# Attention scores of two heads side by side, each in half of TensorE's rows

## The chip, the cores and the metric

The kernel runs on one core of one Trainium2 chip. The metric is the device time of one execution in microseconds. The median of three runs before the change is 1058.26 us (1051.83 to 1059.3).

## The reference

One transformer layer on `x` of 32 sequences, 256 tokens each, width 128, all in float32. First `x = x + attention(layernorm(x))` with 16 heads of depth 8:

```python
q = _split_heads(x @ wq, B, S)      # (32, 16, 256, 8); k and v alike
scores = jnp.einsum('bhqd,bhkd->bhqk', q, k) / jnp.sqrt(jnp.float32(DEPTH))
weights = jax.nn.softmax(scores, axis=-1)
attn = jnp.einsum('bhqk,bhkd->bhqd', weights, v)
return concat @ wo + bo
```

Then `x = x + moe(layernorm(x))`: a router takes the two best of 8 experts for each of the 8192 tokens, each expert is a two-layer MLP (128 to 512 to 128) with a squared ReLU, and a shared MLP of the same form is added for all tokens.

## The kernel before, in words

The attention part is a software pipeline over the 32 sequences ("batches"). Step t works on several of them at once: layernorm of batch t+3, projection of q and k for t+2, of v for t+1, the scores of t, the transposed scores and exponentials of t-2, the end of their products with v, normalisation and output projection for t-3, the second layernorm and the router for t-4. Each engine runs its own program, written out by hand, as 16 head slots h = 0..15 per step; semaphores tie the engines together. Nothing reorders the work: each engine executes in the order written.

**Scores with split operands.** q and k in float32 are split into three bfloat16 parts. The parts of q and k go out to DRAM (`q_parts`, `k_parts`) and come back as rows of two stacks in SBUF, `q_stack` (inside the tile `place`) and `k_stack`: all 9 products of the three parts, depth 8 each, make 72 rows (`KR`), filled with zeros up to 96 (`KS`). One matmul over 96 rows then gives a head's scores for 128 queries (`scores`, L691, into `ps_s`, three banks by `S_BANK`). VectorE takes the negated row maximum of both halves (`row_max`, L1042). These maxima, split into three parts again, transposed (`maxT`, L700) and copied (`mT`), become three further rows of `q_stack` against ones in `k_stack`, so that the transposed scores (`scoresT`, L709, 99 rows, into `ps_st`, two banks) come out with the maximum already subtracted. ScalarE takes the exponential (`exp`, L880, into `probs`), and `pv` (L720) multiplies with v: four heads in four column groups of the array, two visits per four heads.

**What orders TensorE.** In slot h come the other work of the slot, then `scores(t, h)`, `scoresT(t - 2, h)`, then a `pv` visit in slots 1, 2, 5, 6, 9, 10, 13 and 14. The other work: transposition of the normalised rows (`xnT_use`, slot 0), `project_v` (L680, slot 3), `oT` (L734, end of slot 4), `maxT` (slot 5), `xn2T_use` (L742, slot 7), `concT_use` (L750, slot 8), `project_o` (L757, slot 10), `route` (L768, end of slot 10), `project_qk` (L672 and L673, slot 12). `scores(t, h)` waits for the row maximum that last read its bank; `scoresT(c, h)` waits until exponential h-2 is done, so that one bank is computed while ScalarE reads the other.

**ScalarE** has in its slots, besides the exponential: copies out of PSUM in slots 0, 3 (two: `v_copy` L872 and `o_copy` L887), 5, 7, 8, 11 (two) and 12 (`q_hi`), ahead of the exponential of the slot, and two after it in slots 9 and 14 (`qk_mid`, L926). **VectorE** has `stats_in` (slot 10), `residual` and two small ones (11), `stats_out` (12) and `qk_left` (L1037, slot 13) ahead of the row maximum of the slot. In steps with routing, small operations of the router stand in further slots.

**SyncE's queue** issues nearly all transfers in program order. At the start it loads x and the weights, then fills the spare rows of both stacks from a constant tile (`filler`: L417 and L420, 12 transfers), loads the shared weights and enters the steps: for each batch, one store of the q parts (L502), three of the k parts (L505), three loads of the q stack (L484), one of the k stack (L487), and one for the maxima (L495). The fills precede the first store of parts (L502) in the queue.

After the attention, the shared MLP and the 39 tiles of the experts run; the change doesn't touch them.

Of the kernel before, what the change touches and what calls it, by code (L numbers as in the profile page):

```python
# [12 lines left out]
P = 128  # L13
TILE = 512
PRE = 8
EPS = 1e-5
U = 4
# [113 lines left out]
def attention_and_shared(nc, x, wq, wk, wv, wo, bo, router_w, shared_fc, shared_proj, slot_rows, table, ident,  # L131
# [10 lines left out]
    KR = PARTS * PARTS * DH  # L142
    KS = 96
    KM = KS + PARTS
# [20 lines left out]
    STORED = 16 * (1 + PARTS)  # L165
    STACKED = 16 * (PARTS + 1)

    with ExitStack() as ctx:
# [23 lines left out]
        q_stack = expert_buffers.place[0:KM, :].bitcast(BF16).rearrange("p (n h t) -> p n h t", n=U, h=H)  # L192
        k_stack = sb("k_stack", [KM, U, H, S], BF16)
        filler = sb("filler", [P, 2, P], BF16)
# [6 lines left out]
        m_parts = sb("m_parts", [P, QB, P // H, H], BF16)  # L201
        m_rest = sb("m_rest", [P, QB, H])
# [60 lines left out]
        q_dram = nc.dram_tensor("q_parts", (2, PARTS, DH, H, S), BF16, kind="Internal").ap()  # L263
        xn2_rows = nc.dram_tensor("xn2_rows", (B * S, D), F32, kind="Internal").ap()
        k_dram = nc.dram_tensor("k_parts", (2, PARTS, PARTS, DH, H, S), BF16, kind="Internal").ap()
# [97 lines left out]

        x_rows = x.rearrange("b s d -> (b s) d")
# [41 lines left out]
        def _(sp):  # L406
# [48 lines left out]
            def step(t):  # L455
# [35 lines left out]
                b = t - 1  # L491
                if b.on:

                    wait(sp, shared_free, shared_after(t, "mT"))
                    sp.dma_start(q_stack[KS:KM, b.mod(U), :, :], mT[:, :]).then_inc(m_stacked[b.mod(2)], 16)  # L495
                b = t + 2
                if b.on:


                    wait(sp, qk_lo_ready, b.times(1, 1))  # L500
                    part = qk_parts[:, b.mod(2), :, :, :]
                    sp.dma_start(q_dram[b.mod(2)].rearrange("i d h t -> (d h) i t"),  # L502
                                 part[:, :, 0, :]).then_inc(parts_stored[b.mod(2)], 16)
                    for i in range(PARTS):
                        sp.dma_start(k_dram[b.mod(2), :, i].rearrange("j d h t -> (d h) j t"),  # L505
                                     part[:, :, 1, :]).then_inc(parts_stored[b.mod(2)], 16)
# [45 lines left out]
        def _(pool):  # L552
# [5 lines left out]
            pool.memset(filler[:, 0, :], 0.0).then_inc(consts_ready, 1)  # L558
            pool.memset(filler[:, 1, :], 1.0).then_inc(consts_ready, 1)
# [94 lines left out]
        def _(pe):  # L654
            pe.wait_ge(consts_ready, 5)
# [28 lines left out]
            def scores(b, h):  # L684
                if h == 0:
                    if b.i is None and b.c == 0:
                        pe.wait_ge(rows_filled, 16 * 3 * U)
                    wait(pe, stacked[b.mod(2)], b.turn(2, STACKED, STACKED))
                wait(pe, max_done, b.times(H, h + 1 - S_AGO[h]))
                for q in range(QB):  # L690
                    last = pe.matmul(ps_s[S_BANK[h]][:, q, :], q_stack[0:KS, b.mod(U), h, q * P:(q + 1) * P],  # L691
                                     k_stack[0:KS, b.mod(U), h, :], start=True, stop=True, skip_group_check=True)
                last.then_inc(scores_done, 1)

            def maxT(t):
# [3 lines left out]
                for q in range(QB):  # L699
                    last = pe.transpose(ps_shared_bf[:, q * P:(q + 1) * P],  # L700
                                        m_parts[:, q, :, :].rearrange("p i h -> p (i h)"), ident_bf[:, :])
                last.then_inc(mT_done, 1)

            def scoresT(b, h):
# [3 lines left out]
                for k in range(QB):  # L708
                    last = pe.matmul(ps_st[h % 2][:, k, :], k_stack[0:KM, b.mod(U), h, k * P:(k + 1) * P],  # L709
                                     q_stack[0:KM, b.mod(U), h, :], start=True, stop=True, skip_group_check=True)  # L710
                last.then_inc(scoresT_done, 1)
# [76 lines left out]
            def step(t):  # L788
                l, a, m, c, e, f = t + 2, t + 1, t - 1, t - 2, t - 3, t - 4
                for h in range(H):  # L790
# [14 lines left out]
                    if t.on:  # L805
# [838 lines left out]
```

## Time and profile before

| | us |
|---|---|
| median of three runs | 1058.26 |
| the profiled execution | 1053.55 |
| span of its core | 1051.8 |

The span is the time from the first to the last instruction of the core; the execution's own time has 1.75 us around it. Of the span, 0 to 38 us pass before the first scores; about 520 us go by in the steps in which scores and transposed scores run together; then the last steps, the shared MLP and the experts.

The profile names engines PE (TensorE's matmuls), PEld (its weight loads), DVE (VectorE), ACT (ScalarE), POOL (GpSimd) and SP or SPq (SyncE and its queue). A matmul's duration in the rows contains its way through the array: two matmuls of 256 columns that start 0.11 us apart are listed together as 0.38 us. What one costs the queue of TensorE is read from the distance of starts. "Idle before" is in square brackets, with what ended it.

### The profile page before, as it was taken

The page shows a single profiled execution, that of the slowest core. Times are in us where ns is not written, and L with a number is a line of the kernel's source. Part 1 is how long each engine was busy: PE and PEld are TensorE (multiplying, and loading weights), DVE is VectorE, ACT ScalarE, POOL GpSimd, SP SyncE. Part 2 cuts the span into 40 slices and gives each one's busy share as a digit, 9 for nine tenths or more (in the row PEclk, how much of TensorE's full clock was granted, in tenths as well). Part 3 has the DMA queues.
Part 4 walks back from the last instruction along what each step waited for, and adds up shares of the span by engine and source line. Part 5 has one row for each costly group of instructions (what it writes and reads, how often), then busy time and mean ns, then how long its engine had stood idle before and what let it go on. Part 6 is the DMA issues. An engine that isn't in the chain of part 4 may idle for free. (4 is left out here: it accounts for less than half of the span.)

```text
span 1051.8 us, 24736 instructions
## 1 busy us (share of the span) xinstructions
PE 945.3 (90%) x7696; PEld 677.5 (64%) x7696; DVE 730.3 (69%) x1830; ACT 605.9 (58%) x1228; POOL 514.5 (49%) x690
## 2 busy tenths in 40 slices
PE   2499999999999999999998965969999999999993
PEld 1256665655555556565554445858999999899983
DVE  1588889888888788888886423326777777777571
ACT  1147777777777767777775853734544455444440
POOL 3213433354656564555553565502555555555586
PEclk9869999999999999999998987988999999999997
DMA  6666565656676766666654224843555555554397
GB/s 138 161 150 162 133 175 145 169 159 175 171 181 164 188 167 164 166 185 168 180 151 124 67 76 134 185 130 92 158 157 148 148 150 158 154 152 138 98 316 247
DMA packets 185932, 165.21 MB, mean 157 GB/s; under 512 B 21964, under 2 KB 171596, under 8 KB 181260
## 3 DMA queue, kind: packets, MB, share of 16 engines
q1 hardware_dynamic: 176780, 145.64, 52.1%
q0 software_dynamic: 9088, 18.76, 5.4%
q8 instruction: 35, 0.57, 0.2%
q14 instruction: 29, 0.24, 0.1%
HBM read 100.89 MB, written 60.99 MB: 154 GB/s over the span
## 5 line engine op out<-in xcount | busy, mean ns | idle before, releaser
L1042 DVE TENSOR_REDUCE neg_max<-ps_s 128x2 f32<-128x512 f32 x512 | 344.3, 686 | 93.8 <-PE ps_s L691 87.4
L880 ACT ACTIVATE probs<-ps_st 128x512 f32<-128x512 f32 x512 | 292.6, 599 | 93.3 <-PE ps_st L709 87.7
L691 PE MATMUL ps_s<-k_stack,place 96*128 96x256 bf16 x1024 | 203.4, 283 | 25.1 <-DMA k_stack<-k_parts 18.9
L1424 POOL DMA_INDIRECT pair_rows<-y_e,marks x156 | 150.7, 966 | 138.7 <-DVE y_e L1554 102.8
L1513 ACT ACTIVATE hid_e<-relu_e 128x512 f32<-128x512 f32 x188 | 113.4, 628 | 171.5 <-DVE relu_e L1566 170.4
L709 PE MATMUL ps_st<-place,k_stack 99*128 99x256 bf16 x1024 | 197.3, 275 | 5.2 <-DMA place<-mT 2.5
L720 PE MATMUL ps_o<-probs,v_aug 128*32 128x256 f32 x2048 | 165.2, 395 | 0.7 <-ACT probs L880 0.7
L691 PEld LDWEIGHTS ps_s<-k_stack,place 96*128 96x128 bf16 x1024 | 87.0, 102 | 101.5 <-DVE neg_max L1042 50.3
L609 POOL DMA_INDIRECT slot_rows<-leaving,choice_row x128 | 126.5, 988 | 48.8 <-issue 36.0
L1473 PE MATMUL ps_ye<-place,hid_e 128*128 128x128 f32 x1248 | 145.7, 275 | 0.0
L1473 PEld LDWEIGHTS ps_ye<-place,hid_e 128*128 128x128 f32 x1248 | 142.7, 192 | 0.2
L1566 DVE TENSOR_SCALAR relu_e<-ps_he 128x512 f32<-128x512 f32 x188 | 122.1, 686 | 21.4 <-PE ps_he L1462 12.0
L1462 PE MATMUL ps_he<-xT_parts,fc_parts 128*128 128x512 f32 x468 | 121.9, 411 | 4.7 <-DVE fc_parts L1531 2.9
L586 POOL TENSOR_TENSOR rstd<-mv,eps_sb 128x2 f32<-128x2 f32 x64 | 12.5, 195 | 212.9 <-DVE mv L1023 209.7
L709 PEld LDWEIGHTS ps_st<-place,k_stack 99*128 99x128 bf16 x1024 | 97.3, 98 | 29.1 <-ACT probs L880 7.1
L1462 PEld LDWEIGHTS ps_he<-xT_parts,fc_parts 128*128 128x128 f32 x468 | 87.8, 194 | 26.1 <-issue 4.3
L634 POOL TENSOR_TENSOR qk_parts<-qk_rest,qk_parts 128x512 bf16<-128x512 f32 x32 | 37.0, 1156 | 88.1 <-ACT qk_parts L926 88.1
L720 PEld LDWEIGHTS ps_o<-probs,v_aug 128*32 128x32 f32 x2048 | 40.6, 108 | 55.2 <-issue 45.3
L1531 DVE TENSOR_TENSOR fc_parts<-place,fc_parts 128x512 fp32r<-128x512 f32 x39 | 27.2, 697 | 52.5 <-ACT fc_parts L1500 52.5
L1554 DVE TENSOR_SCALAR y_e<-ps_ye,marks 128x128 f32<-128x128 f32 x156 | 43.9, 344 | 15.0 <-PE ps_ye L1473 14.9
L590 POOL TENSOR_TENSOR rstd<-rstd,minus_half 128x2 f32<-128x2 f32 x64 | 45.0, 704 | 0.0
L843 PE MATMUL ps_s<-chunk_parts,sfc_parts 128*128 128x512 f32 x96 | 31.7, 480 | 13.3 <-DVE chunk_parts L1189 11.7
(153 smaller groups left out, 1199.1 us busy)
## 6 DMA issues: line engine op xcount, KB each, us to landing
k_parts<-qk_parts SPq DMA_DIRECT2D x96, 192.0 KB
place<-q_parts SPq DMA_DIRECT2D x96, 192.0 KB
k_stack<-k_parts SPq DMA_DIRECT2D x32, 576.0 KB
place<-slot_rows SPq DMA_DIRECT2D x39, 260.0 KB, 3.0
place<-in_w_fc SPq DMA_DIRECT2D x39, 256.0 KB
place<-in_w_proj SPq DMA_DIRECT2D x39, 256.0 KB, 3.1
leaving<-xn_rows SPq DMA_DIRECT2D x64, 128.0 KB
parts_in<-pair_rows SPq DMA_DIRECT2D x32, 256.0 KB, 4.3
```

Of the source, the lines that this page charges most:

```text
L590: pool.tensor_tensor(rs[:, :], rs[:, :], minus_half[:, :], ALU.pow).then_inc(chain, 1)
L609: pool.indirect_dma_start(out=slot_rows, out_offset=bass.IndirectOffsetOnAxis(choice_row[:, r, at:at + 1], 0), in_=leaving[:, b.mod(U), q, ...
L691: last = pe.matmul(ps_s[S_BANK[h]][:, q, :], q_stack[0:KS, b.mod(U), h, q * P:(q + 1) * P], k_stack[0:KS, b.mod(U), h, :], start=True, sto ...
L709: last = pe.matmul(ps_st[h % 2][:, k, :], k_stack[0:KM, b.mod(U), h, k * P:(k + 1) * P], q_stack[0:KM, b.mod(U), h, :], start=True, stop=T ...
L720: last = pe.matmul(ps_o[32 * j:32 * j + 32, 0:S], v_aug[:, b.mod(U), k, 4 * g + j, second:second + 2, :].rearrange("p a c -> p (a c)"), pr ...
L880: act.activation(probs[:, h % 8, :, :], ps_st[h % 2][:, :, :], ACT.Exp, scale=SCALE).then_inc(exp_done, 1)
L1042: dve.tensor_reduce(neg_max[:, b.mod(2), :, h], ps_s[S_BANK[h]][:, :, :], AX.X, ALU.max, negate=True).then_inc(max_done, 1)
L1424: pool.indirect_dma_start(out=pair_rows, out_offset=bass.IndirectOffsetOnAxis(marks[:, b.mod(V), q, 1:2].bitcast(I32), 0), in_=y[:, b.mod( ...
L1462: last = pe.matmul(ps_h[f][:, :], weights, xT_parts[:, b.mod(V), x, :], start=n == 0, stop=n == len(PRODUCTS) - 1)
L1473: last = pe.matmul(ps_y[b.mod(V)][:, q, :], hid[:, b.mod(V), f, q * P:(q + 1) * P], proj_sb[:, f, :] if shared(b) else proj[:, b.mod(V), f ...
L1513: act.activation(hid[:, b.mod(V), f, :], relu[:, f % 2, :], ACT.Square).then_inc(hid_done, 1)
L1566: dve.tensor_scalar(relu[:, f % 2, :], ps_h[f][:, :], 0.0, None, ALU.max).then_inc(relu_done, 1)
```

## The change

Three things change together.

1. Only 6 of the 9 products of parts are kept (`PAIRS`), so a head needs 48 rows (51 with the maxima). No zero rows are left.
2. Two heads share the stacks: even heads lie in rows 0 to 50, odd heads in rows 64 to 114. A matmul of one head uses half of the array's rows. At even slots TensorE issues the scores of heads h and h+1 alternately (`scores`, now four matmuls), at odd slots the transposed scores of two heads (`scoresT`). Each pair waits once, for what its later head needs: `scores_free(t, h, h + 1)` and `scoresT_free(c, h - 1, h)`.
3. The transfers follow: per batch three stores of q parts, three of k parts, four loads of 48 rows, two for the maxima; at the start two fills in place of twelve.

```diff
+    PAIRS = ((0, 0), (1, 0), (2, 0), (0, 1), (1, 1), (0, 2))
+    HALF = P // 2
+    HH = H // 2
+    KR = len(PAIRS) * DH
+    KM = KR + PARTS
...
-            sp.wait_ge(consts_ready, 5)
-            for n in range(U):
-                for stack in (q_stack, k_stack):
-                    sp.dma_start(stack[KR:KS, n, :, :].rearrange("p h t -> p (h t)"),
-                                 filler[:, 0:1, :].broadcast_to([P, (KS - KR) * H * S // P // P, P])
-                                 ).then_inc(rows_filled, 16)
-                sp.dma_start(k_stack[KS:KM, n, :, :].rearrange("p h t -> p (h t)"),
-                             filler[0:96, 1:2, :].broadcast_to([96, PARTS * H * S // P // 96, P])
+            sp.wait_ge(consts_ready, 4)
+            for a in range(2):
+                sp.dma_start(k_stack[a * HALF + KR:a * HALF + KM, :, :, :].rearrange("p n h t -> p (n h t)"),
+                             filler[0:96, 0:1, :].broadcast_to([96, PARTS * U * HH * S // P // 96, P])
                              ).then_inc(rows_filled, 16)
...
-                    for j in range(PARTS):
-                        at = j * PARTS * DH
-                        sp.dma_start(q_stack[at:at + PARTS * DH, b.mod(U), :, :],
-                                     q_dram[b.mod(2)].rearrange("i d h t -> (i d) h t")
-                                     ).then_inc(stacked[b.mod(2)], 16)
-                    sp.dma_start(k_stack[0:KR, b.mod(U), :, :],
-                                 k_dram[b.mod(2)].rearrange("j i d h t -> (j i d) h t")
-                                 ).then_inc(stacked[b.mod(2)], 16)
+                    for a in range(2):
+                        for stack, kept in ((q_stack, q_dram), (k_stack, k_dram)):
+                            sp.dma_start(stack[a * HALF:a * HALF + KR, b.mod(U), :, :],
+                                         kept[b.mod(2), :, :, a * HH:(a + 1) * HH, :].rearrange("n d h t -> (n d) h t")
+                                         ).then_inc(stacked[b.mod(2)], 16)
...
-            def scores(b, h):
+            def scores_free(b, h, upto):
                 if h == 0:
-                    if b.i is None and b.c == 0:
-                        pe.wait_ge(rows_filled, 16 * 3 * U)
                     wait(pe, stacked[b.mod(2)], b.turn(2, STACKED, STACKED))
-                wait(pe, max_done, b.times(H, h + 1 - S_AGO[h]))
-                for q in range(QB):
-                    last = pe.matmul(ps_s[S_BANK[h]][:, q, :], q_stack[0:KS, b.mod(U), h, q * P:(q + 1) * P],
-                                     k_stack[0:KS, b.mod(U), h, :], start=True, stop=True, skip_group_check=True)
-                last.then_inc(scores_done, 1)
+                wait(pe, max_done, b.times(H, upto + 1 - S_AGO[upto]))
+
+            def scores(b, h, q):
+                rows = slice(h % 2 * HALF, h % 2 * HALF + KR)
+                done = pe.matmul(ps_s[S_BANK[h]][:, q, :], q_stack[rows, b.mod(U), h // 2, q * P:(q + 1) * P],
+                                 k_stack[rows, b.mod(U), h // 2, :], start=True, stop=True, skip_group_check=True)
+                if q == QB - 1:
+                    done.then_inc(scores_done, 1)
...
+            def scoresT_free(b, h, upto):
                 if h == 0:
-                    wait(pe, m_stacked[b.mod(2)], b.turn(2, 16, 16))
-                wait(pe, exp_done, b.times(H, h - 1))
...
+                wait(pe, exp_done, b.times(H, upto - 1))
...
-                    if t.on:
-                        scores(t, h)
-                    if c.on:
-                        scoresT(c, h)
+                    if h % 2 == 0 and t.on:
+                        scores_free(t, h, h + 1)
+                        for q in range(QB):
+                            scores(t, h, q)
+                            scores(t, h + 1, q)
+                    if h % 2 == 1 and c.on:
+                        scoresT_free(c, h - 1, h)
+                        for k in range(QB):
+                            scoresT(c, h - 1, k)
+                            scoresT(c, h, k)
```

TensorE in a full step, slots 6 and 7, before. L691 are scores, L709 transposed scores, L720 a `pv` visit, L742 `xn2T_use`.

```order
L691 MATMUL ps_s<-k_stack,place 128x256 [waits max_done]
L691 MATMUL ps_s<-k_stack,place 128x256
L709 MATMUL ps_st<-place,k_stack 128x256 [waits exp_done]
L709 MATMUL ps_st<-place,k_stack 128x256
L720 MATMUL ps_o<-probs,v_aug 32x256 [waits exp_done]
L720 MATMUL ps_o<-probs,v_aug 32x256 x3
L742 MATMUL ps_shared<-ident,xn 128x128 [waits xn2_ready,shared_free]
L742 MATMUL ps_shared<-ident,xn 128x128
L691 MATMUL ps_s<-k_stack,place 128x256 [waits max_done]
L691 MATMUL ps_s<-k_stack,place 128x256
L709 MATMUL ps_st<-place,k_stack 128x256 [waits exp_done]
L709 MATMUL ps_st<-place,k_stack 128x256
```

The same slots after (L696 scores, L720 transposed scores, L732 `pv`, L754 `xn2T_use`):

```order
L696 MATMUL ps_s<-k_stack,place 128x256 [waits max_done]
L696 MATMUL ps_s<-k_stack,place 128x256 x3
L732 MATMUL ps_o<-probs,v_aug 32x256 [waits exp_done]
L732 MATMUL ps_o<-probs,v_aug 32x256 x3
L754 MATMUL ps_shared<-ident,xn 128x128 [waits xn2_ready,shared_free]
L754 MATMUL ps_shared<-ident,xn 128x128
L720 MATMUL ps_st<-place,k_stack 128x256 [waits exp_done]
L720 MATMUL ps_st<-place,k_stack 128x256 x3
```

Both heads' scores have moved into slot 6 and both transposed scores into slot 7, behind the `pv` visit and the transposition.

TensorE in slots 12 to 15 after (L677 and L678 are `project_qk`); before, each slot had its own L691 pair and L709 pair, as above:

```order
L677 MATMUL ps_turn<-xnT,wq_sb 128x256 [waits conc_ready,shared_free]
L678 MATMUL ps_turn<-xnT,wk_sb 128x256
L696 MATMUL ps_s<-k_stack,place 128x256 [waits max_done]
L696 MATMUL ps_s<-k_stack,place 128x256 x3
L720 MATMUL ps_st<-place,k_stack 128x256 [waits exp_done]
L720 MATMUL ps_st<-place,k_stack 128x256 x3
L732 MATMUL ps_o<-probs,v_aug 32x256 [waits o_ready,exp_done]
L732 MATMUL ps_o<-probs,v_aug 32x256 x3
L696 MATMUL ps_s<-k_stack,place 128x256 [waits max_done]
```

The last of these, the scores of heads 14 and 15, waits for the row maxima of heads 12 and 13, since head 15 takes the bank of head 13.

## Rows read from the trace of the kernel before

**Rows 1.** The page: busy time of TensorE, its granted clock in 40 slices.

```profile
PE 945.3 (90%) x7696; PEld 677.5 (64%) x7696; DVE 730.3 (69%) x1830; ACT 605.9 (58%) x1228; POOL 514.5 (49%) x690
PEclk9869999999999999999998987988999999999997
```

**Rows 2.** Busy time by stretch: all steps with both score kinds; one clean step.

```profile
core 0: us, PE busy (x) PEld busy (x) DVE busy (x) ACT busy (x) POOL busy (x), PEclk, DMA share, GB/s
62.19:582.64 520.45, 501.06 (x4721) 301.33 (x4721) 435.35 (x1118) 374.38 (x806) 247.36 (x387) 0.98 0.62 163
144.13:160.63 16.50, 16.47 (x158) 10.08 (x157) 13.94 (x33) 12.52 (x28) 6.00 (x11) 1.00 0.59 153
```

**Rows 3.** Timeline of TensorE in the clean step: start us, us, engine, line.

```profile
147.09 0.71 PE L680 MATMUL ps_shared<-wv_sb,xnT 128*128 128x128 f32 x4
147.63 0.38 PE L691 MATMUL ps_s<-k_stack,place 96*128 96x256 bf16 x2
...
148.55 0.66 PE L734 MATMUL ps_turn<-ident,o_sb 128*128 128x128 f32 x4
...
149.15 0.38 PE L691 MATMUL ps_s<-k_stack,place 96*128 96x256 bf16 x2
...
150.26 0.39 PE L691 MATMUL ps_s<-k_stack,place 96*128 96x256 bf16 x2
...
150.49 0.38 PE L709 MATMUL ps_st<-place,k_stack 99*128 99x256 bf16 x2
...
150.80 0.64 PE L720 MATMUL ps_o<-probs,v_aug 128*32 128x256 f32 x8
...
151.37 0.44 PE L742 MATMUL ps_shared<-ident,xn 128*128 128x128 f32 x2
...
151.64 0.38 PE L691 MATMUL ps_s<-k_stack,place 96*128 96x256 bf16 x2
...
156.66 0.60 PE L672 MATMUL ps_turn<-xnT,wq_sb 128*128 128x256 f32 x2
...
157.52 0.38 PE L691 MATMUL ps_s<-k_stack,place 96*128 96x256 bf16 x2
```

**Rows 4.** Timeline of ScalarE in the same step.

```profile
147.83 0.38 ACT L872 ACTIVATE v_aug<-ps_shared 128x256 f32<-128x256 f32 x1 [0.61 <-PE ps_shared L680]
148.12 0.38 ACT L887 ACTIVATE o_sb<-ps_o 128x256 f32<-128x256 f32 x1
148.38 1.09 ACT L880 ACTIVATE probs<-ps_st 128x512 f32<-128x512 f32 x2
...
150.91 0.60 ACT L880 ACTIVATE probs<-ps_st 128x512 f32<-128x512 f32 x1 [0.52 <-PE ps_st L709]
```

**Rows 5.** Timeline in the last steps, where transposed scores wait for the exponential.

```profile
583.06 1.68 ACT L880 ACTIVATE probs<-ps_st 128x512 f32<-128x512 f32 x3 [0.52 <-PE ps_st L709]
583.72 0.39 PE L709 MATMUL ps_st<-place,k_stack 99*128 99x256 bf16 x2 [0.47 <-ACT probs L880]
```

**Rows 6.** Timeline of VectorE: row maxima back to back, and `qk_left`.

```profile
53.34 4.27 DVE L1042 TENSOR_REDUCE neg_max<-ps_s 128x2 f32<-128x512 f32 x7
...
158.62 0.68 DVE L1037 TENSOR_TENSOR qk_rest<-ps_turn,qk_parts 128x512 f32<-128x512 f32 x1
```

**Rows 7.** Timeline of TensorE's weight loads: eight bfloat16 loads in a row.

```profile
402.43 0.27 PEld L784 LDWEIGHTS ps_o<-chosen,ones_bf 128*128 128x128 bf16 x8
```

**Rows 8.** Timeline of the start: low parts of batch 0, last fill, first store, first scores.

```profile
14.72 1.16 POOL L634 TENSOR_TENSOR qk_parts<-qk_rest,qk_parts 128x512 bf16<-128x512 f32 x1 [3.20 <-ACT qk_parts L926]
...
18.70 1.46 SPq L420 DMA_DIRECT2D k_stack<-filler  x1
...
22.31 0.48 SPq L502 DMA_DIRECT2D q_parts<-qk_parts  x1
...
37.99 1.44 PE L691 MATMUL ps_s<-k_stack,place 96*128 96x256 bf16 x6 [7.50 <-DMA k_stack<-k_parts]
```

**Rows 9.** All waits of the scores for the k stack (total, times, longest); the longest in a step.

```profile
PE ps_s L691 <- DMA k_stack<-k_parts: 18.9, 10, 7.5
...
565.75 0.61 PE L691 MATMUL ps_s<-k_stack,place 96*128 96x256 bf16 x2 [3.81 <-DMA k_stack<-k_parts]
```

More of the change, by code:

```diff
@@ L14 @@
 TILE = 512
+STACK_COLUMNS = 4704
 PRE = 8
@@ L164, in attention_and_shared @@
     CHUNKS = PRE
-    STORED = 16 * (1 + PARTS)
-    STACKED = 16 * (PARTS + 1)
+    STORED = 16 * 6
+    STACKED = 16 * 4
     with ExitStack() as ctx:
@@ L200, in attention_and_shared @@
         neg_max = sb("neg_max", [P, 2, QB, H])
-        m_parts = sb("m_parts", [P, QB, P // H, H], BF16)
-        m_rest = sb("m_rest", [P, QB, H])
+        m_parts = sb("m_parts", [P, QB, P], BF16)
+        m_split = m_parts[:, :, 0:PARTS * H].rearrange("p q (a i j) -> p q a i j", a=2, i=PARTS)
+        m_rest = sb("m_rest", [P, QB, 2, HH])
         mT = sb("mT", [PARTS * H, S], BF16)
@@ L362, in attention_and_shared, with other @@
         S_AGO = [next(n for n in range(1, H) if S_BANK[h - n] == S_BANK[h]) for h in range(H)]
+        def other(h):
+            return h + 1 - 2 * (h % 2)
         x_rows = x.rearrange("b s d -> (b s) d")
@@ L494, in step @@
                     wait(sp, shared_free, shared_after(t, "mT"))
-                    sp.dma_start(q_stack[KS:KM, b.mod(U), :, :], mT[:, :]).then_inc(m_stacked[b.mod(2)], 16)
+                    for a in range(2):
+                        sp.dma_start(q_stack[a * HALF + KR:a * HALF + KM, b.mod(U), :, :],
+                                     mT[a * PARTS * HH:(a + 1) * PARTS * HH, :]).then_inc(m_stacked[b.mod(2)], 16)
                 b = t + 2
@@ L501, in step @@
                     part = qk_parts[:, b.mod(2), :, :, :]
[L502 to L506, printed above, removed]
+                    q_rows = q_dram[b.mod(2)].rearrange("n d h t -> (d h) n t")
+                    k_rows = k_dram[b.mod(2)].rearrange("n d h t -> (d h) n t")
+                    for rows, first, count in ((q_rows, 0, 3), (q_rows, 3, 2), (q_rows, 5, 1)):
+                        sp.dma_start(rows[:, first:first + count, :],
+                                     part[:, 0:count, 0, :]).then_inc(parts_stored[b.mod(2)], 16)
+                    for first, step, last in ((0, 3, 1), (1, 3, 1), (2, 3, 2)):
+                        sp.dma_start(k_rows[:, first:first + step + 1:step, :],
+                                     part[:, 0:last + 1:last, 1, :]).then_inc(parts_stored[b.mod(2)], 16)
             steps(sp, step)
@@ L654, in _ @@
         def _(pe):
-            pe.wait_ge(consts_ready, 5)
+            pe.wait_ge(consts_ready, 4)
             pe.wait_ge(consts_loaded, 16 * 6)
@@ L700, in maxT, with scoresT @@
                     last = pe.transpose(ps_shared_bf[:, q * P:(q + 1) * P],
-                                        m_parts[:, q, :, :].rearrange("p i h -> p (i h)"), ident_bf[:, :])
+                                        m_parts[:, q, :], ident_bf[:, :])
                 last.then_inc(mT_done, 1)
-            def scoresT(b, h):
+            def scoresT_free(b, h, upto):
                 if h == 0:
-                    wait(pe, m_stacked[b.mod(2)], b.turn(2, 16, 16))
-                wait(pe, exp_done, b.times(H, h - 1))
[L708 to L711, printed above, removed]
+                    if b.i is None and b.c == 0:
+                        pe.wait_ge(rows_filled, 16 * 2)
+                    wait(pe, m_stacked[b.mod(2)], b.turn(2, 32, 32))
+                wait(pe, exp_done, b.times(H, upto - 1))
+            def scoresT(b, h, k):
+                g = other(h)
+                rows = slice(g % 2 * HALF, g % 2 * HALF + KM)
+                done = pe.matmul(ps_st[h % 2][:, k, :], k_stack[rows, b.mod(U), g // 2, k * P:(k + 1) * P],
+                                 q_stack[rows, b.mod(U), g // 2, :], start=True, stop=True, skip_group_check=True)
+                if k == QB - 1:
+                    done.then_inc(scoresT_done, 1)
             def pv(b, n, k):
@@ L879, in exp @@
                     wait(act, pv_done, b.times(G, h // 4 - 1))
-                act.activation(probs[:, h % 8, :, :], ps_st[h % 2][:, :, :], ACT.Exp,
+                act.activation(probs[:, other(h) % 8, :, :], ps_st[h % 2][:, :, :], ACT.Exp,
                                scale=SCALE).then_inc(exp_done, 1)
@@ L930, in mT_copy @@
                 wait(act, mT_done, b.times(1, 1))
-                wait(act, m_stacked[(b - 1).mod(2)], (b - 1).turn(2, 16, 16))
+                wait(act, m_stacked[(b - 1).mod(2)], (b - 1).turn(2, 32, 32))
                 act.activation(mT[:, :], ps_shared_bf[0:PARTS * H, 0:S], ACT.Copy).then_inc(shared_free, 1)
@@ L1046, in split_max @@
                 b = t - 1
-                nm = neg_max[:, b.mod(2), :, :]
+                nm = neg_max[:, b.mod(2), :, :].rearrange("p q (j a) -> p q a j", a=2)
                 if part == 0:
@@ L1612, in by_depth @@
     def by_depth(w):
-        return w.reshape(d, heads, -1).transpose(0, 2, 1).reshape(w.shape)
+        return w.reshape(d, heads // 2, 2, -1).transpose(0, 3, 2, 1).reshape(w.shape)
     paired = [8 * g + 4 * second + j for g in range(heads // 8) for j in range(4) for second in range(2)]
```

28 lines of the change are left out of this document (12 added, 16 removed).

## The prediction, made before the changed kernel ran

> **What bounds the kernel now.** The page first: TensorE is busy 90% of the span and has its full clock in nearly all slices [rows 1]. Busy matmuls include their way through the array, so this alone proves nothing. The stretches come next: from 62.19 to 582.64 us 30 steps run with both kinds of scores, 17.35 us each on average, and a clean one takes 16.50 us [rows 2]. VectorE is busy 13.94 us of those and ScalarE 12.52, so neither sets the step. The timeline of the clean step shows TensorE going from one piece of work to the next without a gap [rows 3]. What each piece costs is the distance of starts:
>
> - Two scores matmuls 0.23 us (150.26 to 150.49). Two transposed scores and the way into a `pv` visit 0.31 (to 150.80), so the way in costs about 0.09. A `pv` visit until the next work 0.57 (to 151.37).
> - `xn2T_use` 0.27 (to 151.64), and I take the same for `xnT_use` and `concT_use`, which are also two transpositions. `project_v` 0.54 (147.09 to 147.63), also taken for `project_o` and `route`. `oT` and `maxT` together 0.60 (148.55 to 149.15). `project_qk` 0.86 (156.66 to 157.52) [rows 3].
>
> So TensorE's own work is the step today, with slack in ScalarE and VectorE.
>
> **What the change does to TensorE's work.** A pair is four matmuls, two at a time if the halves of the array work side by side. No row shows row halves, but the column groups of `pv` bound it: eight matmuls of 256 float32 columns finish in 0.64 us where the two of `project_qk`'s first product take 0.60 [rows 3]. The other bound is one after another, 0.46 us. I take side by side, 0.24 us: bfloat16 weight loads don't stand against it, eight go by in 0.27 us [rows 7]. There are 16 pair visits per step, each 0.22 us shorter: -3.5 us. Against that, half-row work now borders on full-row work at 12 more places. A change of the array's form costs 0.09 us into a `pv` visit [rows 3]; I take 0.1 for each, with zero as the lower bound: +1.2 us. TensorE's work falls from 16.5 to about 14.2 us per step. For the switch of form the Trainium skill (TensorEngine Tiling (Array Packing), Key Properties) says that changing the tiling mode drains TensorE; the visits to `pv` agree. If a form of rows drained nothing, the step below would be 0.5 us shorter.
>
> **What it does to the waits.** A transposed pair waits until both exponentials of the pair before are done, and both banks are then empty. ScalarE stands from there until the new results arrive. That is a chain of its own: 0.42 us from the pair's start to the first exponential (150.49 to 150.91, today for two matmuls in turn, the same for two rounds side by side), two exponentials 1.09 (the first 0.50 until the second starts), and 0.06 from the end of an exponential (583.06 + 1.68 - 1.09 = 583.65) to TensorE's start (583.72) [rows 4, 5]. Copies that stand between the two exponentials of a pair lengthen it: `v_copy` 0.29, `o_copy` 0.26 (147.83, 148.12, 148.38) [rows 4]; I take 0.26 for other 256-column copies and 0.50 for `qk_mid`. From one transposed pair to the next, whichever is longer:
>
> - 0/1 to 2/3: TensorE. Pair 0.24, 0.09 + 0.57, pair 0.24, 0.09 + 0.57, `project_v` 0.54, 0.1: **2.44**.
> - to 4/5: exponential 2, `v_copy` and `o_copy` end 0.42 + 0.50 + 0.29 + 0.38 = 1.59 after the pair; only then `oT` and `maxT` 0.60, plus 0.15: **2.34**. TensorE's own work here is 1.2.
> - to 6/7: TensorE, with `xn2T_use`: **2.17**.
> - to 8/9: exponential 6 and `xn2T`'s copy end at 1.30, then 0.05, `concT_use` 0.27, 0.1, pair 0.24: **1.96**.
> - to 10/11: TensorE, two `pv` visits, `project_o` and `route`: **3.08**.
> - to 12/13: ScalarE. 0.42 + 0.50, two copies 0.40, 0.60, 0.06: **1.98**.
> - to 14/15: VectorE. Scores 12/13 start 0.7 before transposed pair 12/13. Their maxima with `qk_left` between are three operations of 0.60 to 0.68, so 0.42 + 1.92 + 0.06 later scores 14/15 may start, since they need both maxima; then pair 0.24, `pv` 0.66, and up to 0.1 because `q_hi` is late: **2.7** [rows 6].
> - to 0/1 of the next step: ScalarE, `qk_mid` between two exponentials: **2.08**.
>
> The sum is 18.75, against 16.50 in the clean step. About 4.5 us of it TensorE waits. Today it has no such waits, since each head frees its own bank.
>
> **The sum.** Real steps average 0.85 us above the clean one. Part of that are waits for the k stack, 18.9 us of which 7.5 lie before the first scores, so 11.4/30 = 0.38 a step [rows 2, 8, 9]. Loads of both stacks fall from 1152 to 768 KB a batch, so I let these waits go. Of the rest (steps with router operations, scattering) I keep 0.3. A step is then 19.05 us: 30 x (19.05 - 17.35) = **+51 us**. More transfers on SyncE's queue (two stores, one for the maxima, some 0.4 us each) are covered by its gaps in each step; if not, they would delay loads that are needed a step later.
>
> **Start**: the last fill issues at 18.70 and the first store at 22.31, though the low parts were ready at 14.72 + 1.16 = 15.88. With two fills left the store goes at about 16: -6.4. From store to first scores it takes 15.7 us; a third less to load gives some 1.5 more: **-8 us** together [rows 8]. **Last steps and first two**: transposed pairs without scores have the ScalarE chain, about +1 us in two steps, and the first two steps lose some 0.5 each by the coarser wait: **+3 us**. The rest of the program has the same work: 0.
>
> 1053.55 (the profiled execution) + 51 - 8 + 3 = 1099.6: I forecast **1100 us**. The profiled execution is 4.7 us below the median of the runs, within their spread of 7.5. With 0.7 us of error in the step either way, this case spans 1080 to 1122. Chance 0.50.
>
> **Rivals.**
>
> - **Waits cost little; TensorE's work decides.** This is the other side: faster. If the waits add under 1.7 us to the 14.2, the change wins. With none that matter the step is 14.2 + 0.3 = 14.5, or ScalarE's chain summed alone (0.42 + 1.09 + 0.06 times 8, with 2.2 us of copies between) near 14.8: 30 x (15.1 - 17.35) = -68, and -8: about 978. For it: TensorE is what is full today. Against: the four places above where something else is last, each read from rows. Chance 0.14.
> - **Half of that.** Waits priced twice too high, step 17.0 to 17.8: 1043 to 1072. Chance 0.12, half of it within 1%.
> - **The halves don't run side by side** (the change doesn't do what it says). Each pair visit takes 0.46: +0.22 twice in the intervals to 2/3, 6/7 and 10/11, once to 8/9 and 14/15, 1.76 us a step: 1100 + 53 = 1153. For it: no row shows two row halves. Against: `pv`'s column groups. Chance 0.11.
> - **The clock falls.** After the wait of 3.81 us two matmuls took 0.61 us where they had 0.38 [rows 3, 9]. The changed step has four stretches in which TensorE stands about 1 us, most of them between heads 12 and 1. If the lower level is granted there in half of the steps, a dense interval of 2.4 us grows by 2: 1100 + 30 = 1130; in all of them 1160. The Trainium skill (TensorE: Matmul & The Clock Gate, Part 1) describes the half-rate level as the default that activity releases; the wait above agrees. Chance 0.13.
>
> **Range and chances.** From 1060, which takes in half of the second rival, to 1152, which leaves out the first rival, the slowest end of the clock and about half of the serial case. A measurement of this kernel can tell about 1% from no change. Faster by more than that 0.16, within 1% 0.07, slower 0.77.
>
> **What would show it.** In the changed profile: first scores near 30 us; steps of about 19 us; starts of the two heads' matmuls almost together; ScalarE idle about 0.45 us before every first exponential of a pair, released by the transposed scores; TensorE waiting for `o_sb`, for the exponential and, before scores 14/15, for the row maximum; waits for the k stack nearly gone. Wrong would be steps under 17 us, which means that the waits overlap; matmul starts 0.11 us apart within a pair; or a granted clock of clearly under 0.98 from 60 to 600 us.

## The result, and the profile after

The changed kernel takes 1126.32 us (median of four runs, 1121.86 to 1133.34) against 1055.05 for the kernel before on the same chips: ratio 1.0685, interval 1.0597 to 1.0772. It is slower, as forecast; the forecast was 1100 us with a range from 1060 to 1152. The profiled execution has a span of 1119.9 us, 68.1 more than before. Times are medians of all runs of a kernel; the ratios leave out runs that are over 1.5% above its fastest, which is one run of all below (1266.09 us of s_single).

The page of the changed kernel, first the busy time and then the granted clock in 40 slices:

```profile
PE 910.9 (81%) x7696; PEld 582.4 (52%) x7696; DVE 738.2 (66%) x1830; ACT 589.6 (53%) x1228; POOL 514.7 (46%) x689
PEclk8569889899999999889999965797999999999997
```

TensorE is busy 81% where it was 90% [rows 1]. Less work and more time together mean waiting. The clock line has more slices below 9 than before.

Busy time of the changed kernel in four stretches (from xnT's transposition in step 2 to that in step 29; a clean step; the step before it; from `oT` of step 31 to the shared MLP), columns as in rows 2:

```profile
54.73:585.73 531.00, 421.81 (x4256) 188.62 (x4254) 399.78 (x1019) 324.22 (x729) 224.73 (x355) 0.93 0.51 126
134.49:153.21 18.72, 14.64 (x159) 6.73 (x157) 13.94 (x33) 12.08 (x27) 6.00 (x11) 1.00 0.47 115
111.92:134.49 22.57, 18.70 (x159) 7.93 (x157) 14.11 (x33) 12.08 (x27) 6.00 (x11) 0.77 0.39 95
627.07:691.98 64.91, 46.73 (x391) 21.62 (x391) 22.03 (x76) 33.08 (x75) 27.54 (x40) 0.67 0.18 56
```

The first and the last of these stretches in the kernel before:

```profile
62.19:527.59 465.40, 451.46 (x4255) 272.74 (x4255) 394.55 (x1017) 338.88 (x731) 224.69 (x355) 0.99 0.63 167
571.50:621.30 49.80, 40.66 (x392) 21.26 (x391) 22.42 (x77) 34.00 (x75) 24.59 (x36) 0.94 0.19 61
```

So the 68.1 us come together: the start up to step 2 is 7.5 us shorter (54.73 against 62.19), 27 steps take 65.6 more (19.67 us each against 17.24), the two and a half steps to `oT` of step 31 take 2.6 less (41.3 against 43.9, where the wait of 3.81 us stood), the last steps take 15.1 more (64.91 against 49.80), and the rest 2.6 less. A clean step has 18.72 us against 16.50 [rows 2]. In the step of 22.57 us the same 159 matmuls run, but the granted clock is 0.77: part of the step is at 1.2 GHz, the rest at 2.4. VectorE and ScalarE have the same work in both steps, so the 3.85 us between them are TensorE's. Five of the 27 steps are of this kind. Three more are lower in part: the first of the 27 has 21.00 us at a granted clock of 0.57, and two have 20.1 and 20.2 us at 0.92.

The timeline of TensorE in the clean step, each transposed pair (L720) and what it waited for:

```profile
136.34 0.39 PE L720 MATMUL ps_st<-place,k_stack 51*128 51x256 bf16 x4 [0.81 <-ACT probs L898]
...
138.77 0.39 PE L720 MATMUL ps_st<-place,k_stack 51*128 51x256 bf16 x4
...
140.40 0.66 PE L746 MATMUL ps_turn<-ident,o_sb 128*128 128x128 f32 x4 [1.01 <-ACT o_sb L905]
...
141.10 0.39 PE L720 MATMUL ps_st<-place,k_stack 51*128 51x256 bf16 x4
...
143.26 0.39 PE L720 MATMUL ps_st<-place,k_stack 51*128 51x256 bf16 x4
...
144.61 0.44 PE L762 MATMUL ps_shared<-ident,conc 128*128 128x128 f32 x2 [0.96 <-ACT xn2T L912]
...
145.21 0.38 PE L720 MATMUL ps_st<-place,k_stack 51*128 51x256 bf16 x4
...
148.17 0.39 PE L720 MATMUL ps_st<-place,k_stack 51*128 51x256 bf16 x4
...
150.09 0.39 PE L720 MATMUL ps_st<-place,k_stack 51*128 51x256 bf16 x4
...
151.99 0.39 PE L696 MATMUL ps_s<-k_stack,place 48*128 48x256 bf16 x4 [0.94 <-DVE neg_max L1060]
...
152.89 0.39 PE L720 MATMUL ps_st<-place,k_stack 51*128 51x256 bf16 x4
...
155.06 0.61 PE L720 MATMUL ps_st<-place,k_stack 51*128 51x256 bf16 x4 [0.81 <-ACT probs L898]
```

Two things are to be seen. Four matmuls of a pair are through in 0.39 us, as long as two of them took before [rows 3]: the halves run side by side. By the distance of starts, a pair and the way to the next work take 0.32 us (152.89 to 153.21), where two matmuls and the way into `pv` took 0.31. And four waits of 0.8 to 1.0 us stand in every step, 3.7 us together: for `o_sb`, for `xn2T`, for the row maxima ahead of scores 14/15 and for the exponentials ahead of transposed pair 0/1. In the last row the same four matmuls take 0.61 us: the clock has fallen again, 1.85 us into the next step, behind three waits of 0.94, 0.21 and 0.81 us (the second is not shown). The two longest waits of the step, for `o_sb` and `xn2T`, have no fall behind them.

ScalarE's side of one such wait, the same step:

```profile
139.20 0.60 ACT L898 ACTIVATE probs<-ps_st 128x512 f32<-128x512 f32 x1 [1.36 <-PE ps_st L720]
139.69 0.38 ACT L890 ACTIVATE v_aug<-ps_shared 128x256 f32<-128x256 f32 x1
139.96 0.39 ACT L905 ACTIVATE o_sb<-ps_o 128x256 f32<-128x256 f32 x1
140.22 0.62 ACT L898 ACTIVATE probs<-ps_st 128x512 f32<-128x512 f32 x1
```

ScalarE had nothing for 1.36 us, then has the exponential and both copies at once, while TensorE waits for the second copy until 140.40.

### The profile page after: what moved, and what is told of

Same layout as the page of the kernel before. It is cut to its first block and busy times, and to the rows that moved or that the text cites. A ratio compares the mean times of both kernels' runs of the same rounds, so it can differ in the third digit from the quotient of the medians.

```text
span 1119.9 us, 24665 instructions
## 1 busy us (share of the span) xinstructions
PE 910.9 (81%) x7696; PEld 582.4 (52%) x7696; DVE 738.2 (66%) x1830; ACT 589.6 (53%) x1228; POOL 514.7 (46%) x689
## 5 line engine op out<-in xcount | busy, mean ns | idle before, releaser
L732 PE MATMUL ps_o<-probs,v_aug 128*32 128x256 f32 x2048 | 179.3, 428 | 1.2 <-ACT probs L898 1.2
L696 PE MATMUL ps_s<-k_stack,place 48*128 48x256 bf16 x1024 | 109.0, 294 | 53.7 <-DVE neg_max L1060 43.8
L720 PE MATMUL ps_st<-place,k_stack 51*128 51x256 bf16 x1024 | 107.7, 291 | 37.3 <-ACT probs L898 34.2
L696 PEld LDWEIGHTS ps_s<-k_stack,place 48*128 48x128 bf16 x1024 | 33.6, 97 | 132.2 <-DVE neg_max L1060 85.6
L720 PEld LDWEIGHTS ps_st<-place,k_stack 51*128 51x128 bf16 x1024 | 33.1, 96 | 88.8 <-issue 47.1
L732 PEld LDWEIGHTS ps_o<-probs,v_aug 128*32 128x32 f32 x2048 | 43.3, 114 | 63.6 <-issue 43.1
L1572 DVE TENSOR_SCALAR y_e<-ps_ye,marks 128x128 f32<-128x128 f32 x156 | 43.9, 344 | 14.5 <-PE ps_ye L1491 14.4
L746 PE MATMUL ps_turn<-ident,o_sb 128*128 128x128 f32 x128 | 24.6, 323 | 30.6 <-ACT o_sb L905 30.6
```

Of the source, the lines that this page charges most:

```text
L696: done = pe.matmul(ps_s[S_BANK[h]][:, q, :], q_stack[rows, b.mod(U), h // 2, q * P:(q + 1) * P], k_stack[rows, b.mod(U), h // 2, :], start ...
L720: done = pe.matmul(ps_st[h % 2][:, k, :], k_stack[rows, b.mod(U), g // 2, k * P:(k + 1) * P], q_stack[rows, b.mod(U), g // 2, :], start=Tr ...
L732: last = pe.matmul(ps_o[32 * j:32 * j + 32, 0:S], v_aug[:, b.mod(U), k, 4 * g + j, second:second + 2, :].rearrange("p a c -> p (a c)"), pr ...
```

## The experiments

Every kernel was timed beside the kernel before; the ratios are to it. Where an edit is one of the two issue loops in slot h, the diffs are against the changed kernel.

**One pairing at a time.** Three kernels give the pairs up, for the transposed scores, for the scores, and for both. Everything else of the change stays: 48 rows, two halves, smaller transfers, short start.

```diff
 t_single, both_single:
-                    if h % 2 == 1 and c.on:
-                        scoresT_free(c, h - 1, h)
-                        for k in range(QB):
-                            scoresT(c, h - 1, k)
-                            scoresT(c, h, k)
+                    if c.on:
+                        scoresT_free(c, h, h)
+                        for k in range(QB):
+                            scoresT(c, h, k)
 s_single, both_single:
-                    if h % 2 == 0 and t.on:
-                        scores_free(t, h, h + 1)
-                        for q in range(QB):
-                            scores(t, h, q)
-                            scores(t, h + 1, q)
+                    if t.on:
+                        scores_free(t, h, h)
+                        for q in range(QB):
+                            scores(t, h, q)
```

> The changed kernel with the transposed scores back at one head per slot, each waiting for its own bank; the scores stay in pairs. Theory of the waits: ScalarE's chain goes, and TensorE's work is 14.2 + 1.8 us for transposed scores in turn, with VectorE's wait ahead of scores 14/15 left; steps of 16.3 to 17 us against 18.7 in the changed kernel, the granted clock of the steps stays full; about 1045 us. Rival (half-row matmuls and changes of form cost the time, not the waits): above 1100.

> The changed kernel with the scores back at one head per slot; the transposed scores stay in pairs. Theory of the waits: ScalarE's chain stays, TensorE's intervals get 0.2 us longer, only the wait ahead of scores 14/15 shrinks: clean steps of 18 to 18.6 us, 1090 to 1115. Rival (VectorE's wait matters most): below 1070.

> The changed kernel with both kinds of scores back at one head per slot; 48 rows, two halves, the smaller transfers and the short start stay. Theory: no waits for pairs; TensorE's 16.5 us plus about 1.2 for changes of form, less what scores and transposed scores of a slot gain by lying in different halves: steps of 16 to 17.5, start 7 us earlier, no waits for the k stack: 1015 to 1055. Rival (changes of form cost much more than 0.1 us): above 1070.

Measured: t_single 1110.82 us (ratio 1.0532, 1.0479 to 1.0586), s_single 1235.34 (1.1694, 1.163 to 1.1758), both_single 1004.21 (0.9527, 0.9473 to 0.9582). Steps of the three, columns as in rows 2. t_single, a clean step and one with a fall of the clock:

```profile
128.69:145.67 16.98, 15.37 (x158) 7.74 (x157) 13.21 (x33) 12.44 (x28) 5.99 (x11) 1.00 0.55 126
252.73:272.70 19.97, 18.52 (x174) 9.23 (x173) 15.70 (x43) 12.70 (x29) 9.94 (x15) 0.83 0.54 135
```

s_single, likewise:

```profile
92.42:111.32 18.90, 15.71 (x157) 7.61 (x156) 14.41 (x33) 12.07 (x27) 5.98 (x11) 1.00 0.51 113
111.32:140.80 29.48, 26.48 (x158) 11.31 (x157) 15.01 (x34) 12.19 (x27) 5.99 (x11) 0.53 0.29 73
```

both_single, a clean step:

```profile
97.58:112.83 15.25, 14.57 (x159) 6.93 (x157) 13.43 (x33) 12.43 (x28) 5.99 (x11) 1.00 0.62 141
```

In clean steps both_single has 15.25 us, t_single (pairs of scores) 16.98, s_single (pairs of transposed scores) 18.90, and the changed kernel 18.72. The pair of transposed scores is what costs most, 3.65 us a step; with it, the pair of scores costs nothing more. These differences are not waits alone, since the three kernels also differ in what can lie side by side. Step less busy time of TensorE is 0.68, 1.61, 3.19 and 4.08 us in that order, so by this measure 2.5 of the 3.65 us are standing and 1.1 are longer work (busy 14.57 against 15.71 us).

Two of the expectations missed in time: t_single was to take 1045 and took 1111, s_single 1090 to 1115 and took 1235. The clean steps are near where they were to be (17.0; s_single 18.9, 0.3 above its range), and the lower clock takes far more of the time. In t_single ten of the 27 steps have it, about every second one from 250 us on, and its last steps, as a whole at 1.2 GHz, take 73.2 us where they took 49.8 before:

```profile
602.38:675.56 73.18, 64.52 (x390) 25.92 (x389) 22.16 (x76) 35.18 (x75) 26.07 (x38) 0.50 0.14 45
```

In s_single whole runs of steps take 28.3 to 29.9 us at a granted clock of about 0.53. The clock was a theory of its own that these two had not reckoned with, so it was tested next. Less waiting does not go with fewer falls here: t_single stands 1.61 us in a clean step and the changed kernel 4.08, and t_single has more steps with a fall. Why stays open.

both_single is faster than the kernel before and the changed one, and faster than its expectation of 1015 to 1055; its clean step is shorter than forecast too (16 to 17.5). Its profiled span is 49.4 us shorter than before. Of these 9.5 are the start, 33.3 the 27 steps (432.1 us against 465.4), and 7.6 the two and a half steps behind them; the last steps and the rest are 1 us longer.

**Side by side in another way.** In the changed kernel, and in all variants but same_half below, slot h has the transposed scores of the other head of the pair, `other(h)`, so that they lie in the half that the slot's scores leave free. Here the two kinds of scores are issued alternately.

```diff
+                    if t.on:
+                        scores_free(t, h, h)
+                    if c.on:
+                        scoresT_free(c, h, h)
+                    for q in range(QB):
+                        if t.on:
+                            scores(t, h, q)
+                        if c.on:
+                            scoresT(c, h, q)
```

(in place of both loops over pairs)

> Side by side are now the scores of one head and the transposed scores of another, which lie in opposite halves, in every slot; both waits are for one head each. Theory: TensorE's work as in the changed kernel, 14.2 us, and both double buffers kept: steps of 14.5 to 15.5 us, 970 to 1000. Rival (side by side gains nothing in practice or the joined waits cost as much as the pairs): 1040 or more.

Measured: 1009.5 us (0.957, 0.9504 to 0.9636), clean steps of 15.3 us. The steps are in the range, the time 10 us above it, with no gain over both_single. The timeline of both_single says why it couldn't gain. In the program a slot's four matmuls stand as two scores, then two transposed scores, start us first:

```profile
128.95 0.28 PE L696 MATMUL ps_s<-k_stack,place 48*128 48x256 bf16 x1
...
128.95 0.28 PE L720 MATMUL ps_st<-place,k_stack 51*128 51x256 bf16 x1
...
129.06 0.27 PE L696 MATMUL ps_s<-k_stack,place 48*128 48x256 bf16 x1
129.07 0.27 PE L720 MATMUL ps_st<-place,k_stack 51*128 51x256 bf16 x1
```

The first transposed matmul starts with the first of the scores, ahead of the second of the scores, which stands before it in the program. They lie in opposite halves, and TensorE puts them side by side by itself. That each engine executes in the order written, as the description of the kernel before has it, does not hold for these starts.

**The clock.** Eighteen matmuls of no use per step, where TensorE stands between heads 14 and 1, in the changed kernel (keep_busy) and in s_single (s_single_busy):

```diff
+            def keep_busy(count, start=False):
+                for _ in range(count):
+                    pe.matmul(ps_o[:, 384:512], ident_bf[:, :], ident_bf[:, :], start=start, stop=True,
+                              skip_group_check=True)
...
+                    if h == 14 and c.on:
+                        keep_busy(6)
+                    if h == 0 and c.on:
+                        keep_busy(4)
...
+                    if h == 1 and c.on:
+                        keep_busy(8)
...
+            keep_busy(1, True)
             steps(pe, step)
```

> The changed kernel with 18 matmuls of no use per step (128 columns, bfloat16, into a free part of a PSUM bank) where TensorE stands between heads 14 and 1: 6 ahead of scores 14/15, 4 behind the first transposition, 8 ahead of transposed pair 0/1. Theory of the clock: the steps at the lower level (3.7 us longer each in the changed kernel, five of them, and the last steps) go, clean steps stay at 18.7 to 18.9; about 1095 to 1105. Rival (the lower level has another cause): 1126 or more, since work was added.

> The kernel with pairs of transposed scores alone (s_single, 1235 us, many steps of 28.4 to 29.5 us at the lower clock beside steps of 18.9) with the same 18 useless matmuls per step. Theory of the clock: nearly all steps become 18.9 us; about 1095 to 1120. Rival: stays above 1200.

Measured: keep_busy 1097.0 us (1.0377, 1.0301 to 1.0452), s_single_busy 1125.75 (1.069, 1.0598 to 1.0781). Added work makes the one kernel 29 us and the other 110 us faster, by their medians. keep_busy from step 2 to step 29 and one step of it:

```profile
55.15:562.52 507.37, 428.78 (x4743) 210.30 (x4741) 398.40 (x1019) 323.91 (x729) 224.30 (x355) 1.00 0.54 132
128.88:147.61 18.73, 15.86 (x177) 7.80 (x175) 13.95 (x33) 12.07 (x27) 5.99 (x11) 1.00 0.50 115
```

The clean step is as long as in the changed kernel, 18.73 against 18.72, and now every step has the full clock: 18.79 us each on average, where the changed kernel has 19.67. Over 27 steps that is 23.6 us, of which five steps like the one shown make 19. Work put where TensorE stood between heads 14 and 1 takes the falls in the full steps away; whether the place matters, or only the added work, was not tested. The expectation that the last steps would lose the lower clock too missed: they take 62.4 us at 0.77 against 64.9 at 0.67.

```profile
605.59:667.97 62.38, 45.86 (x432) 22.75 (x433) 21.82 (x76) 33.06 (x75) 27.11 (x39) 0.77 0.18 56
```

s_single_busy, just above its range of 1095 to 1120, has steps of 19.24 us and two places at the lower clock among the 27 steps: the first (22.79 us at 0.54), and one of 29.34 us at 0.59, ahead of which TensorE stood 3.14 us without another engine shown as the cause (which makes the step before it 22.45 us). A clean step, that wait and its last steps:

```profile
131.71:150.94 19.23, 16.62 (x175) 8.61 (x175) 14.32 (x33) 12.08 (x27) 5.99 (x11) 1.00 0.46 112
483.36 0.68 PE L670 MATMUL ps_shared<-ident,xn 128*128 128x128 f32 x2 [3.14 <-issue]
635.45:693.37 57.92, 39.92 (x434) 20.34 (x435) 22.06 (x76) 33.07 (x75) 27.13 (x40) 0.92 0.20 62
```

The mean granted clocks of the two profiled executions are 0.962 and 0.942, against 0.91 in the changed kernel and 0.82 in s_single.

**The bank of head 15.**

```diff
-        S_BANK = [h % 3 for h in range(H - 1)] + [1]
+        S_BANK = [h % 3 for h in range(H)]
...
-                wait(pe, max_done, b.times(H, upto + 1 - S_AGO[upto]))
+                wait(pe, max_done, b.times(H, max(h + 1 - S_AGO[h], upto + 1 - S_AGO[upto])))
```

> The changed kernel with head 15's scores in head 12's bank, so scores 14/15 wait for the row maximum of head 12 alone. Theory: the interval from transposed pair 12/13 to 14/15 falls from 2.8 to about 1.9 us, clean steps 17.8 to 18.1, and with TensorE standing less there fewer steps at the lower clock: 1075 to 1105. Rival (ScalarE's chain would fill the place): clean steps still above 18.5.

Measured: 1084.99 us (1.0255, 1.0171 to 1.0338). A clean step of it:

```profile
124.17:141.88 17.71, 14.57 (x158) 6.74 (x157) 13.42 (x33) 12.08 (x27) 5.99 (x11) 1.00 0.51 121
```

One microsecond a step, and 0.1 us under the range that was expected: the wait for the maxima of both heads 12 and 13 was real, and ScalarE didn't fill its place. The time is in its range. In the profiled execution one of the steps between 3 and 29 was long (26.15 us at 0.61), where the changed kernel has five.

**Where both_single's gain lies.** The scores and the transposed scores of a slot in the same half:

```diff
         def other(h):
-            return h + 1 - 2 * (h % 2)
+            return h
```

(in both_single)

> both_single (1004 us, clean steps 15.25) with the scores and the transposed scores of a slot in the same half of the rows, so that they can't run side by side; everything else as there. Theory (TensorE starts the transposed scores beside the scores when they lie in opposite halves): clean steps 17 to 17.7 us, since 16 x 0.11 to 0.22 us come back; 1050 to 1075. Rival (the gain of both_single is only the smaller transfers and the waits): stays within 10 us of 1004.

Measured: 1046.09 us (0.9889, 0.9808 to 0.9969), 4 us under the range, with clean steps of 16.68 us. So the halves side by side save both_single 1.43 us in the clean step and 28.4 us in the 27 steps, which without that are only 4.9 us under the kernel before (460.5 against 465.4). The other difference of the two profiled executions is the clock: same_half's last steps ran at 0.50 and took 24.6 us more.

```profile
52.50:512.98 460.48, 448.18 (x4256) 236.09 (x4255) 386.52 (x1017) 342.00 (x731) 224.31 (x356) 1.00 0.59 145
52.73:484.82 432.09, 406.54 (x4256) 193.47 (x4255) 382.84 (x1017) 337.32 (x731) 224.34 (x356) 0.98 0.64 155
```

The clean steps came out below the 17 to 17.7 expected. One reason would be that scores of one slot can still lie beside transposed scores of the slot before, which are in the other half; that wasn't tested by itself.

**Order within a pair.**

```diff
-                        for q in range(QB):
-                            scores(t, h, q)
-                            scores(t, h + 1, q)
+                        for n in range(2):
+                            for q in range(QB):
+                                scores(t, h + n, q)
```

(and the same for the transposed pair, in the changed kernel)

> The changed kernel with the four matmuls of a pair issued head by head (both of the first head, then both of the second). Theory, formed on the trace of both_single, where matmuls of the other half started beside earlier ones: TensorE lets the halves run side by side whatever the order inside the four, so clean steps stay at 18.7 to 18.8 and the time within 1% of 1126. Rival (matmuls only overlap with their neighbour in the order): the pair takes 0.1 us more, steps of 19.2 to 19.6, about 1145.

Measured: 1128.69 us (1.0738, 1.0699 to 1.0777), clean steps of 18.74 to 18.75 us. The four matmuls of a pair still go by in 0.40 us:

```profile
163.08 0.40 PE L720 MATMUL ps_st<-place,k_stack 51*128 51x256 bf16 x4
163.40 0.70 PE L677 MATMUL ps_turn<-xnT,wq_sb 128*128 128x256 f32 x2
```

The alternation written into the change is of no account, as expected.

**The last steps of both_single.** keep_busy's matmuls only in the two steps with transposed scores and no scores (`if h == 14 and c.on and not t.on` and alike).

> both_single (1004 us) with the 18 useless matmuls per step in the two last steps alone, those with transposed scores but no scores. If the lower clock in that stretch costs something there, up to 5 us less; if it comes later (in the steps without either), no change.

Measured: 1000.97 us (0.9518, 0.9491 to 0.9546) against 0.9527 (0.9473 to 0.9582) of both_single. The intervals overlap: nothing is shown. These two are the fastest kernels here.

## Why the prediction was right and where it was off

**The step.** Forecast 18.75 us for the clean step, measured 18.72. From transposed pair to transposed pair, by the timeline above (2/3, 4/5 and so on to the next 0/1): 2.43, 2.33, 2.16, 1.95, 2.96, 1.92, 2.80 and 2.17 us, where the prediction had 2.44, 2.34, 2.17, 1.96, 3.08, 1.98, 2.7 and 2.08. The four waits are where they were put. The misses of the intervals go both ways, so that the sum hits to 0.03 us is in part luck. The largest is the interval to 10/11: `route` had been taken at `project_v`'s price, with the change of form 0.64, and took 0.55 (147.62 to 148.17). The sign named for the chain, ScalarE idle about 0.45 us before every first exponential, did not come: the idle times in the clean step go from nothing to 1.7 us, since the forecast's own intervals leave ScalarE more time wherever TensorE or VectorE is last. TensorE's rest is as forecast too: side by side [rows 3, 7], and 0.1 us for a change of form: `xn2T_use` took 0.27 us to the next scores before [rows 3], now 0.38 until the transposed pair (142.88 to 143.26 in the same step):

```profile
142.88 0.44 PE L754 MATMUL ps_shared<-ident,xn 128*128 128x128 f32 x2
143.26 0.39 PE L720 MATMUL ps_st<-place,k_stack 51*128 51x256 bf16 x4
```

**The mean step without the clock.** Forecast 19.05, keep_busy has 18.79: the 0.3 kept for routing and scattering was 0.2 too much. The waits for the k stack went in the changed kernel, as forecast; the one left is the first, at the start (both_single, with its shorter steps, has 5.8 us of them again):

```profile
PE ps_s L696 <- DMA k_stack<-k_parts: 8.4, 1, 8.4
```

**The start.** The first store was issued at 15.90 us and the first scores began at 26.95, 11 us earlier than before [rows 8], where 8 were forecast: from store to first scores it took 11.05 us instead of 15.7, 4.6 less where 1.5 were put. Of the 11, 7.5 us are left at step 2. So the first two steps gave 3.5 us back, where 1 had been put. The two misses cancel.

```profile
15.90 1.43 SPq L508 DMA_DIRECT2D q_parts<-qk_parts  x3
...
26.95 0.61 PE L696 MATMUL ps_s<-k_stack,place 48*128 48x256 bf16 x4 [8.40 <-DMA k_stack<-k_parts]
```

**The step that failed is the clock.** The forecast's sum had no term for it; it stood as a rival with a chance of 0.13 and a price of 30 us for half of the steps. It came together with the forecast's own case, and by the forecast's own sign for being wrong, a granted clock clearly under 0.98 from 60 to 600 us: it is 0.93. The place was right: in the clean step's successor it fell behind the waits between heads 12 and 1. The price of a fall was not. Here are the transposed pairs of that step up to the clock's return:

```profile
155.06 0.61 PE L720 MATMUL ps_st<-place,k_stack 51*128 51x256 bf16 x4 [0.81 <-ACT probs L898]
...
159.32 0.61 PE L720 MATMUL ps_st<-place,k_stack 51*128 51x256 bf16 x4
...
162.42 0.61 PE L720 MATMUL ps_st<-place,k_stack 51*128 51x256 bf16 x4
...
165.66 0.39 PE L720 MATMUL ps_st<-place,k_stack 51*128 51x256 bf16 x4
```

The first interval has 4.26 us instead of 2.43, which is near the 2 us forecast; the next two have 3.10 and 3.24 instead of 2.33 and 2.16, and for these nothing had been put. So a fall costs 3.7 to 4.0 us a step. There are five such steps of 27 instead of half, and with the three that are lower in part the clock costs 23.6 us in the full steps.

**The last steps** were the second place: 15.1 us more where 2 were forecast for them, with a granted clock of 0.67 in the stretch where it had been 0.94. s_single_busy, which has the same pairs of transposed scores there, takes 57.9 us at 0.92. By this comparison about 7 us of the 15.1 are the clock's, and about 8 stay when it is nearly full. The forecast's term for the pairs there, 1 us in each of two steps, was too small; which waits make up the rest was not taken apart.

**Luck.** keep_busy takes 1097 us, three from the forecast, but not because every term was right. In its profile the 27 steps are 42.0 us longer than before, where 27 x 1.7 = 45.9 had been put, and the last steps 12.6 longer instead of 2; the two and a half steps between are 0.8 shorter, where the mean of 1.7 a step would make them some 4 longer. That the changed kernel's 1126 us lie within the range comes from its width: it took in the rival of the clock for half of the steps (1130).

**The rivals.** That the waits cost little is refuted by the rows, and both_single, which gives up the pairs with them, takes 1004 us, 26 above the 978 of that rival. Its condition, waits under 1.7 us, was worked out wrongly: by the prediction's own terms (30 x (14.2 + 0.3 + waits - 17.35) - 5) the change breaks even at waits of 3.0 us, still well under the 4.5 forecast. That the halves don't run side by side is refuted by the pairs' 0.39 us.

More matmuls gave more clock: in the 27 full steps the granted clock is 0.93 in the changed kernel and 1.00 in keep_busy. The rule of the Trainium skill (TensorE: Matmul & The Clock Gate, Part 1) that activity releases the half rate agrees with that, and so does s_single_busy (0.942 for the whole execution against 0.82 of s_single).

## What to carry to other kernels

Before joining the work of two buffers into one piece with one wait, walk each consumer from release to release: two PSUM banks filled together are one buffer, and producer and consumer stand for each other. Here the transposed pairs made a 15 us step 3.65 us longer, about 2.5 of it standing, for a forecast 0.2 us saved per visit. Look for a partner of another kind instead: scores and transposed scores of different heads lie in opposite halves and each keeps its own double buffer; with the rest of the change that gave 5% where the pairs lost 7%. And when a change leaves TensorE standing about 1 us several times per step, price the clock as a term of the sum and not only as a rival: here a fall cost three intervals of a step, not one.

## What the runs showed of the hardware that was not expected

Matmuls in opposite halves of the rows start side by side without being issued alternately, and a later one can start ahead of an earlier one of the other half (128.95 against 129.06 us). The lower clock can hold for long although TensorE is nearly always busy at it: s_single's steps of 28.3 to 29.9 us, 26.48 us busy of 29.48 in the one shown (the way through the array included), go on for several steps in a row, beside others of 18.9 with the same work.
